# One chunk of eight of a depthwise convolution moved from TensorE to ScalarE and VectorE, and the high halves of the other seven made by ScalarE

### What does this kernel compute?

```python
y = ln2d(x, ln1_w, ln1_b)           # mean and variance over the picture, per channel
y = pw(y, pw1_w, pw1_b)             # 64 -> 128 channels
y = dwconv3(y, dw_w, dw_b)          # 3x3, each channel for itself
y = simple_gate(y)                  # product of the two halves of the channels
s = y.mean(axis=(2, 3), keepdims=True)
y = y * jax.nn.sigmoid(pw(s, sca_w, sca_b))
y = pw(y, pw2_w, pw2_b)
x = x + beta1 * y
y2 = ln2d(x, ln2_w, ln2_b)
y2 = simple_gate(pw(y2, pw3_w, pw3_b))
return x + beta2 * pw(y2, pw4_w, pw4_b)
```

### What does the change do?

A batch now has 7 chunks and 28 slots on TensorE. The last 16 rows of each image take another way: `side_up` puts them through the first pointwise layer alone with five plain float32 matmuls, ScalarE moves them to SBUF and makes the first tap, VectorE adds the other eight taps in 16 instructions of 128x1024 elements, and both make the gate of four blocks from it. The high halves of the other chunks are made by ScalarE, in slots 0 and 1 of each four, and no longer by VectorE at slot 0 of each four. With 28 slots the FFN part (last two pointwise layers) begins at slot 12 and its last two steps spill into the next batch; stores and residual loads move accordingly.

```diff
-        SLOTS = CHUNKS * BLOCKS
+        SLOTS = CONVS * BLOCKS            # CONVS = CHUNKS - 1
         PW2_AT = 1
         LN2_AT = PW2_AT + TAIL // 2
-        FFN_AT = LN2_AT + 4
-        LN1_AT = FFN_AT + TAIL - 4
+        FFN_AT = LN2_AT + 3
+        LN1_AT = SLOTS - 7
+        SPILL = FFN_AT + TAIL + 2 - SLOTS
...
+        SIDE_PIECES = ((0, 0, 3), (0, 3, 3), (0, 6, 3), (1, 1, 4), (1, 5, 4))
+        SIDE_AT = 2
+        SIDE_FIRST_AT = SIDE_AT + len(SIDE_PIECES)
+        SIDE_TAPS = [(t, h) for t in range(1, 9) for h in range(2)]
+        TAPS_AT = {8: 1, 9: 1, 10: 2, 11: 2, 12: 2, 13: 1, 14: 1, 15: 1, 17: 1, 18: 1, 19: 1, 21: 1, 22: 1}
+        SIDE_T_AT = SLOTS - 1 - BLOCKS
...
+            def side_up(b, p):                                   # TensorE
+                half, lo, n = SIDE_PIECES[p]
...
+                nc.tensor.matmul(side_bank[:, 0:n * W], side_w1[:, half, :], side_x[:, lo:lo + n, :], start=True,
+                                 stop=True).then_inc(side_up_done, 1)
...
+            def split_half(b, c, half):                          # ScalarE, was VectorE
...
+                nc.scalar.activation(split[:, slot, half * PART_ROWS + lo:half * PART_ROWS + hi, 1:W + 1],
+                                     rawc[:, slot, half * HALF_ROWS + lo:half * HALF_ROWS + hi, :],
+                                     ACT.Copy).then_inc(split_hi, 1)
...
+            def side_norm(b):                                    # ScalarE, slot 0: 128x1152
+            def side_out(b, p):                                  # ScalarE, slots 2 to 6
+            def side_tap_first(b):                               # ScalarE, slot 7: 2 of 128x1024
+            def side_shift(b, k):                                # ScalarE, slots 23 to 26: 64x512
...
+            def side_tap(b, n):                                  # VectorE
+                t, h = SIDE_TAPS[n]
...
+                nc.vector.scalar_tensor_tensor(out=side_half(h), in0=side_window(t, h), scalar=dwc[:, t:t + 1],
+                                               in1=side_half(h), op0=ALU.mult, op1=ALU.add).then_inc(side_tapped, 1)
+            def side_gate(b, k):                                 # VectorE, slots 24 to 27: 64x512
...
                     if tail and 0 <= i - FFN_AT - 2 < TAIL:
                         add_ffn(b - 1, i - FFN_AT - 2)
+                    if conv:
+                        for n in range(TAPS_AT.get(i, 0)):
+                            side_tap(b, sum(m for at, m in TAPS_AT.items() if at < i) + n)
```

More of the change, by code:

```diff
@@ L34, in build @@
     CHUNKS = H // CHUNK_ROWS
+    CONVS = CHUNKS - 1
+    SIDE_ROW = CONVS * CHUNK_ROWS
+    SIDE_ROWS = CHUNK_ROWS // 2 + 1
     BLOCK_ROWS = 4
@@ L261, in build @@
         gtot_ready = sem("gtot_ready")
+        side_landed = sem("side_landed")
+        side_normed = sem("side_normed")
+        side_up_done = sem("side_up_done")
+        side_y_ready = sem("side_y_ready")
+        side_first = sem("side_first")
+        side_tapped = sem("side_tapped")
+        side_t_ready = sem("side_t_ready")
+        side_gated = sem("side_gated")
         sca_done = sem("sca_done")
@@ L362, in build, with side_window, side_half, slots_of @@
         norm_bank = bank[3]
+        side_bank = bank[4]
+        SIDE_PIECES = ((0, 0, 3), (0, 3, 3), (0, 6, 3), (1, 1, 4), (1, 5, 4))
+        SIDE_AT = 2
+        SIDE_FIRST_AT = SIDE_AT + len(SIDE_PIECES)
+        TAP_ROWS = CHUNK_ROWS // 2
+        SIDE_TAPS = [(t, h) for t in range(1, 9) for h in range(2)]
+        TAPS_AT = {8: 1, 9: 1, 10: 2, 11: 2, 12: 2, 13: 1, 14: 1, 15: 1, 17: 1, 18: 1, 19: 1, 21: 1, 22: 1}
+        SIDE_T_AT = SLOTS - 1 - BLOCKS
+        assert sum(TAPS_AT.values()) == len(SIDE_TAPS)
+        def side_window(t, h):
+            lo = h * TAP_ROWS + t // 3
+            return side_y[:, lo:lo + TAP_ROWS, t % 3:t % 3 + W]
+        def side_half(h):
+            return side_acc[:, h * TAP_ROWS:(h + 1) * TAP_ROWS, :]
+        def slots_of(conv):
+            return range(SLOTS if conv else SLOTS + SPILL)
+        def late_bn(i):
+            extra = 2 * TAIL - SLOTS
+            return range(2 * i, 2 * i + 2) if i < extra else range(i + extra, i + extra + 1)
         def part_rows(c, half):
             lo = 1 if c == 0 and half == 0 else 0
-            hi = PART_ROWS - 1 if c == CHUNKS - 1 and half == 1 else PART_ROWS
-            return lo, hi
+            return lo, PART_ROWS
         def block_at(i):
@@ L394, in store, with load_chunk @@
                 sp.dma_start(l0_rows[:, bass.ds(u * 4, 4), :], y[:, slot, :, :]).then_inc(y_stored[slot], 16)
-            def load_chunk(b, c, slot, wait=True):
-                q = b * CHUNKS + c
+            def load_chunk(b, c, wait=True):
+                q = b * CONVS + c
+                slot = q % 2
                 if wait:
@@ L469, in _, with load_side @@
             by_rank(sp, separable, general)
+            def load_side(b):
+                if b > 0:
+                    sp.wait_ge(side_up_done, b * len(SIDE_PIECES))
+                    sp.sem_inc(sp_waited, 1)
+                for s in range(2):
+                    row = SIDE_ROW - 1 + s * (SIDE_ROWS - 1)
+                    sp.dma_start(side_x[64 * s:64 * s + 64, :, :],
+                                 l0_out[b * C:(b + 1) * C, row:row + SIDE_ROWS, :]).then_inc(side_landed, 16)
             def load_res(b, q):
@@ L497, in residuals @@
                         load_res(b, q)
[L499 to L507, removed]
+                if b == 0:
+                    load_side(0)
+                for c in range(CONVS):
+                    if conv and c + 2 < CONVS:
+                        load_chunk(b, c + 2)
+                    elif nxt and c + 2 >= CONVS:
+                        load_chunk(b + 1, c + 2 - CONVS)
+                    if b == 0:
+                        for n in [m for i in range(c * BLOCKS, (c + 1) * BLOCKS) for m in late_bn(i)]:
+                            load_stage(EARLY + n // TAIL, n % TAIL)
+                    if c == 0 and b > 1:
+                        store_out(b - 2, 6)
+                        load_res(b - 1, 2)
+                        store_out(b - 2, 7)
+                        load_res(b - 1, 3)
+                    elif c == 0 and b == 1:
+                        load_res(0, 2)
+                        load_res(0, 3)
+                    if c == 2 and nxt:
+                        load_side(b + 1)
                     if c == 4:
-                        stores(0)
+                        stores(0, 1)
                     if c == 5:
-                        stores(1, 2)
+                        stores(2)
                         residuals(0)
+                        stores(3)
                     if c == 6:
-                        stores(3, 4)
+                        stores(4)
                         residuals(1)
[L516 to L520, removed]
+                        stores(5)
+                if not conv:
+                    stores(6, 7)
             each_batch(sp, batch)
@@ L630, in _ @@
             prep(where(edge_top[:, :], 0))
[L631 to L635, removed]
+            for at, n in ((0, 4), (W - 1, 5)):
+                prep(where(colsum[:, 7:8], n))
+                prep(nc.gpsimd.tensor_tensor(edge_top[:, at:at + 1], edge_top[:, at:at + 1], colsum[:, 7:8], ALU.add))
+            pool.memset(side_y[:, :, 0:W + 2:W + 1], 0.0).then_inc(pads_zeroed, 1)
+            pool.memset(side_y[:, CHUNK_ROWS + 1, 1:W + 1], 0.0).then_inc(pads_zeroed, 1)
             for r in range(BLOCK_ROWS):
@@ L639, in _ @@
             pool.memset(split[:, :, :, 0:W + 2:W + 1].bitcast(F32), 0.0).then_inc(pads_zeroed, 1)
+            pool.wait_ge(pads_zeroed, 3)
             def split_lo(b, c, piece):
-                slot, q = c % 2, b * CHUNKS + c
+                q = b * CONVS + c
+                slot = q % 2
                 half, lo, hi = PIECES[piece]
@@ L667, in batch @@
             def batch(b, conv, tail, nxt):
-                for i in range(SLOTS):
+                for i in slots_of(conv):
                     if tail and 0 <= i - FFN_AT + 1 < TAIL:
@@ L791, in _ @@
                              ident[:, :], start=True, stop=True)
+            nc.tensor.matmul(bank[4][:, P:2 * P], w_nat[:, 0, :, :].rearrange("p a c -> p (a c)"), ident[:, :],
+                             start=True, stop=True)
             for n, dst in ((2, bank[7][:, 3 * P:3 * P + C]), (3, bank[7][:, 3 * P + C:4 * P]), (4, bank[4][:, 0:C])):
@@ L857, in conv_block @@
                 c, j = i // BLOCKS, i % BLOCKS
-                slot, q, n = c % 2, b * CHUNKS + c, b * SLOTS + i
+                q, n = b * CONVS + c, b * SLOTS + i
+                slot = q % 2
                 if j == 0:
                     pe.wait_ge(split_done, (q + 1) * len(PIECES))
+                    if c == 0:
+                        pe.wait_ge(rows_zeroed, b + 1)
                 def window(lanes, half, t):
@@ L906, in pw2_block @@
```

(111 more changed lines are left out.)

61 lines of the change are left out of this document (40 added, 21 removed).

### What does the profiler show before the change?

One profiled execution on the slowest core, in us unless ns is written; L12 is line 12 of the kernel. 1 busy time (PEld: TensorE's weight loads), 2 busy tenths in 40 slices (PEclk: granted clock), 3 DMA queues, 4 the chain that ended last, 5 costly groups with the idle time before them and its releaser, 6 DMA issues.

```text
span 4083.4 us, 126041 instructions
## 1 busy us (share of the span) xinstructions
PE 4008.7 (98%) x49346; PEld 3123.1 (76%) x49346; DVE 2584.3 (63%) x4571; ACT 2289.5 (56%) x3561; POOL 1402.3 (34%) x1104
## 2 busy tenths in 40 slices
PE   7999999999999999999999999999999999999996
PEld 7999999999999997666666666666666666666662
DVE  7566666666666666566666666666666666665666
ACT  4777777777777774354454454454454454454453
POOL 3111111111111113344444444454454454454442
PEclk9999999999999999999999999999999999999998
DMA  2354444444444445744544544544544544544532
GB/s 66 87 140 131 131 131 131 131 131 132 131 132 131 132 131 141 161 106 100 146 107 96 146 109 95 146 109 95 146 109 99 142 110 100 139 113 100 137 97 62
DMA packets 366623, 487.59 MB, mean 119 GB/s; under 512 B 30304, under 2 KB 292704, under 8 KB 341856
## 3 DMA queue, kind: packets, MB, share of 16 engines
q1 hardware_dynamic: 363504, 484.86, 47.3%
q10 hardware_dynamic: 2928, 0.24, 0.0%
HBM read 350.78 MB, written 134.22 MB: 119 GB/s over the span
## 4 chain that ended last, share of the span: by engine, by line
PE 96%; DVE 3%; ACT 1%; issue 1%; POOL 0%; DMA 0%; DVEq 0%; SPq 0%; ACTq 0%; POOLq 0%
PE bank L890 27%; PE bank L700 19%; PE bank L873 14%; PE bank L692 13%; PE bank L927 6%; PE bank L685 6%; PE bank L909 5%; PE bank L918 5%; PE bank L879 1%; DVE gate L1514 1%; ACT t_gate L1124 0%; DVE gate L1207 0%; ACT rawc L1010 0%; DVE res L1498 0%; DVE stats L1504 0%
## 5 line engine op out<-in xcount | busy, mean ns | idle before, releaser
L890 PE MATMUL bank<-split,w_hi 128*128 128x512 f32 x4608 | 1210.6, 408 | 0.0
L651 POOL TENSOR_TENSOR split<-rawc,split 64x640 fp32r<-64x640 f32 (+1 forms) x512 | 778.7, 1521 | 788.5 <-DVE split L1406 758.4
L890 PEld LDWEIGHTS bank<-split,w_hi 128*128 128x128 f32 x4608 | 835.0, 190 | 189.8 <-issue 19.6
L1273 DVE TENSOR_TENSOR gate<-gate,bank 128x512 f32<-128x512 f32 x1024 | 635.0, 682 | 498.1 <-ACT gate L1033 497.8
L1097 ACT ACTIVATE t_gate<-bank,col_o 64x512 f32<-64x512 f32 x512 | 350.2, 684 | 1022.1 <-PE bank L890 1018.2
L1485 DVE SCALAR_TENSOR_TENSOR gate<-bank,col_o,t_gate 64x512 f32<-64x512 f32 x512 | 380.4, 743 | 810.9 <-ACT t_gate L1097 694.4
L700 PE MATMUL bank<-t_out,gate 128*64 128x67 f32 x24576 | 798.6, 223 | 2.2 <-ACT gate L1042 2.2
L700 PEld LDWEIGHTS bank<-t_out,gate 128*64 128x64 f32 x24576 | 762.5, 136 | 35.4 <-issue 1.5
L692 PE MATMUL bank<-t_out,res 64*128 64x134 f32 x8192 | 774.5, 278 | 2.2 <-DVE gate L1273 2.2
L692 PEld LDWEIGHTS bank<-t_out,res 64*128 64x128 f32 x8192 | 723.9, 187 | 20.2 <-issue 2.3
L606 POOL TENSOR_TENSOR res<-res,rawc 128x512 f32<-128x512 f32 x256 | 266.6, 1041 | 1256.9 <-PE bank L685 1248.5
(11 more groups left out here) (149 smaller groups left out, 2996.7 us busy)
## 6 DMA issues: line engine op xcount, KB each, us to landing
rawc<-l_out SPq DMA_DIRECT2D x192, 576.0 KB, 7.3
res<-in_x SPq DMA_DIRECT2D x256, 256.0 KB, 3.1
l_out<-res SPq DMA_DIRECT2D x256, 256.0 KB, 2.3
stage<-l_out SPq DMA_DIRECT2D x512, 128.0 KB, 3.0
res<-l_out SPq DMA_DIRECT2D x128, 512.0 KB, 6.9
out_y<-t_out SPq DMA_DIRECT2D x256, 256.0 KB, 3.3
rawc<-l_out SPq DMA_DIRECT2D x64, 544.0 KB, 6.4
stage<-in_L_conv_pw_w ACTq DMA_DIRECT2D x4, 32.0 KB, 4.0
```

The lines of the kernel that those rows point to most:

```text
L651: pool.tensor_tensor(low, rawc[lanes, slot, half * HALF_ROWS + lo:half * HALF_ROWS + hi, :], low, ALU.subtract).then_inc(split_done, 1)
L890: mm = nc.tensor.matmul(acc[:, :], w_hi[:, t, :], window(slice(0, P), i % 2, t), start=False, stop=(t == 8), skip_group_check=True)
L1273: nc.vector.tensor_tensor(zc, zc, Z_BANKS[2 * i + c][:, :], ALU.max).then_inc(z_ready, 1)
```

### What were the times without the change?

| | |
|---|---|
| median of 3 runs | 4083.55 us (4080.85 to 4083.57) |
| profiled execution: its own time / its span | 4085.22 us / 4083.4 us |
| mean granted TensorE clock | 0.995 |
| busy PE / PEld / DVE / ACT / POOL | 98% / 76% / 63% / 56% / 34% |
| stretch 2020 to 2180 us (160 us): PE, DVE, ACT, POOL busy | 159.96, 104.84, 76.93, 69.70 us |

### What did the forecast say?

TensorE was taken to bound the kernel, 96% of the chain being its own work. From 4083 us, 155 us of matmul time went and 105 us of waits came, 4033 us, shaded to 4028 us; range 3965 to 4065 us.

### Did it help?

Run time stayed within half a per cent, up by 0.31%.

| | before | after |
|---|---|---|
| median | 4081.57 us (4079.44 to 4084.57, 8 runs) | 4094.84 us (4090.9 to 4099.11, 8 runs) |
| profiled span | 4083.4 us | 4095.0 us |
| PE busy | 4008.7 us | 3906.3 us |
| PE not busy (span less busy) | 74.7 us | 188.7 us |
| mean granted TensorE clock | 0.995 | 0.975 |

The ratio is 1.0031, with a 95% interval of 1.002 to 1.0042. The kernel is 13 us slower (0.3%), where 4028 us was forecast.

The account below looks back on a forecast made before the run.

Parts of the forecast that it names:

- The gain: On TensorE: two pairs of blocks removed, 13.7 us, less five float32 matmuls, 4.0 us; net 9.7 us per image, 155 us.
- The waits: TensorE at the FFN's start: 3 us for its weights, about 4 us for its gate; 105 us over fifteen images.
- the sum: Whole kernel: 4083 us, less 155 us of matmul time, plus 105 us of waits, making 4033 us.
- the 5 us that were shaded off for slack: Whole kernel: the forecast lowered from 4033 to 4028 us, as slack elsewhere may absorb part of the waits.
- Part of the waits may be absorbed by slack elsewhere: TensorE's added waits: reason given for shading the forecast from 4033 to 4028 us.
- The one adverse case that was priced: FFN slots: taps, gates and ScalarE's splits delay them, another 4 us per image, 4095 us; chance of slower 0.06.
- Tap length: VectorE: a tap has twice the elements of a 736 ns instruction, estimated at 1.2 us.
- 22 us of work per image and has room: ScalarE: gains some 22 us of work per image and can take it.
- The early FFN start: FFN begins one slot earlier: TensorE wants its weights at about 2065.2, they come near 2068.3, 3 us of wait.

### Why was the prediction wrong?

**The outcome is the sum of three terms.** Matmul time removed: 4008.7 us of PE before, 3853.5 us for the same matmuls as the changed kernel's in a version of it with other slots for the taps, whose clock stayed up (0.992), so 155.2 us less. Time in which TensorE isn't busy: 74.7 us before, 188.7 us after, 114.0 us more. Slow clock: 3906.3 us of PE in the changed kernel against those 3853.5 us, 52.8 us more. The sum is -155.2 + 114.0 + 52.8 = +11.6 us, the difference of the two spans (4083.4 and 4095.0 us). The first and the last term hold only to some 15 us: in a version with filler matmuls, 3944.1 us of PE less 104.7 us of fillers leave about 3840 us for the same matmuls, and both terms would then be larger by about 14 us.

**The main cause** is that VectorE taps stand in front of the bias and the gate that the FFN's first step needs. With only the six of slots 10 to 12 cut to one row of eight, all else the same, the kernel took 4014 us and not 4095: 81 us back, in waits and in slow clock. The waits for the FFN's gate fell from 67.4 to 22.7 us (19.6 us before the change). Four of the six are in the way, for 6.1 us per image; the two of slot 10 end before VectorE has to wait for ScalarE. The cut takes work away, so it doesn't show that the taps would be free in another place.

**The gain was sized right.** The prediction took two pairs of blocks out at 6.8 us each and put five float32 matmuls in at 4.0 us, 9.7 us per image and 155 us in all; 155.2 us were measured, or some 14 us more by the version with fillers.

**The waits were named and nearly sized.** It forecast 3 us per image for the FFN's weights and 4 us for its first gate, 105 us for fifteen images. Measured were 2.8 us and 3.4 us, with 1.4 us more between them that the slow clock filled (3.78 for 2.36 us). So the second would have been 4.8 us at full clock; the four taps in front of it took 6.1 us where the forecast had 4.8. The other small waits (for the attention's sum 13.0 for 3.6 us, for GpSimd's low parts 11.9 for 5.5 us) were left out of the sum. With the clock kept up by fillers, the time without useful matmuls was 4060.8 - 3853.5 = 207.3 us, which is 132.6 us more than the 74.7 us before, against the 105 us of the forecast.

**The step that failed: the sum stopped at the waits.** It took the matmuls behind a wait at full clock. After each wait of 2.8 us and more, the granted clock was 0.50 for some microseconds, and the matmuls behind the second took 1.65 for 0.97 us, 4.07 for 2.40 us and 2.70 for 2.37 us. Over the span, with those behind the first wait, that is the 52.8 us above, of which the 1.4 us per image between the two waits are no extra time, as TensorE would have waited there anyway. With filler matmuls in front of both waits, which VectorE still ends, the kernel took 4064 us: 31 us back with more work on TensorE. So of the 67 us by which the forecast was too low, the clock makes 34 us (profiled spans of 4095.0 and 4060.8 us), the waits 28 us (132.6 for 105 us; had the gain been larger than 155 us, the waits were so by as much), and the 5 us that were shaded off for slack the rest.

**"Part of the waits may be absorbed by slack elsewhere" was wrong in sign.** More was waited than forecast, not less. The one adverse case that was priced, 4095 us through delays in the FFN's slots, gave the right figure by luck: in the changed kernel those slots run almost without waits. But moving the taps there made that case real. With pairs of taps in even FFN slots the kernel took 4205 us and waited 181.3 us for gates; with pairs in odd slots, and the weights made early, 4061 us.

**Tap length: 1.2 us forecast, 1.44 us measured.** The shortest were 1.26 us, those that ran beside GpSimd up to 2.44 us. The forecast had no term for GpSimd.

**ScalarE is a part, not the cause.** "22 us of work per image and has room" holds as a sum (ACT busy went from 2289.5 to 2642.1 us, 65% of the span). With ScalarE's high halves cut to one row, 31 us came back, while the waits for weights and gates stayed at 104.1 us of 109.2 us. What changed is how the waiting is divided, 4.0 and 1.2 us and not 2.8 and 3.4 us in the image looked at, with full clock behind the second; PE busy fell by 17.9 us over the span. That this division came from GpSimd's timing is argued from what ran beside it (the last step of the weights 1.51 for 0.29 us, a pair of taps 2.47 for 3.63 us), not shown by a run of its own.

**The early FFN start** costs the first wait. Taps have no part in it, as VectorE waits 1.37 us for ScalarE just ahead of the weights. Alone it is small: with the weights made one step sooner the kernel took 4070 us, 25 us back, because the second wait grew to 5.1 us. Not tried: weights early and the six taps cut in one kernel, which would tell whether the two waits add; nor the FFN put back by one slot.

### What carries over to other kernels?

Work moved off the bottleneck engine is worth its time only where the engine that takes it has no result to give within the next step; look at what stands behind the new instruction in that engine's order, not at its busy share (VectorE was at 63%). When a change opens a wait on TensorE, price the wait and then the matmuls behind it at half clock: here behind every wait of 2.8 us and more that was looked at, and only seldom behind one of 1.2 us. And a move that shifts the same work to other slots needs the same reckoning there: here three placements gave 4061 (with the weights made early), 4095 and 4205 us.

### What did the runs show of the hardware?

- **The clock after a wait.** Behind TensorE waits of 2.8, 3.4, 4.0 and 5.1 us the six matmuls of the FFN, or the nine behind them, ran at half clock (1.65 us for six, 3.78 us for nine); behind waits of 0.7, 1.2, 1.3 and 1.5 us the six took 0.96 us as before. A wait that short is no safeguard: in the run with pairs of taps in odd slots, behind one of 1.25 us (at 2224 us), the six took 0.96 us but the next nine 3.79 us, at a granted clock of 0.50. That run has two more such stretches (from 2979.8 and 3884.4 us).
- **VectorE and GpSimd in SBUF.** A VectorE instruction with two SBUF inputs (128x1024) took 1.26 us at the shortest and up to 2.44 us beside GpSimd; a 128x128 cast 0.23 and 1.18 us; GpSimd's 128x512 subtraction, 1.29 us at the median, took 3.53 us in one case beside a pair of taps. The Trainium skill, "SBUF — State Buffer", section "Who interferes with whom", says that VectorE instructions with two SBUF inputs contend with GpSimd instructions that read SBUF, and that in a two-port mode, which casts can enter, whichever of the two comes second waits for the whole instruction of the other. The trace agrees in kind: both engines' times grow, by up to the length of one instruction of the other or two.
